# The last step of a graph layer reordered: gate products around the last filters, the second half's update gate last, its blend and stores by quarter

## The diff under test

Only the last step, which has no front, is changed. Its gate uses get a table of PSUM banks of their own, with the three front banks among them, since no front needs them there. TensorE runs GH of both halves, the hidden and message parts of R0 and IN0 ahead of the last filter product (C), and those of Z0 and R1 behind it; then the `xc` parts of R0, IN0, Z0 and R1, then IN1 whole, and Z1 whole as the last one. VectorE makes the last output sum in two halves by graphs, both new-state inputs and both differences before any blend, and handles the second half's blend and final add in two pieces of 256 columns. ScalarE does the Z1 sigmoid in two pieces. The transposes of the second half's second piece write a third bank. The last group's second half is stored in two transfers of one graph each.

```diff
         gate_bank = [gbk[0], gbk[1], cb[0], cb[1], cb[2], gbk[0], gbk[1], cb[0]]
+        last_bank = [fbk[2], gbk[0], gbk[1], fbk[0], fbk[1], cb[0], cb[1], fbk[2]]
+        last_order = (GH0, GH1, R0, IN0, Z0, R1, IN1, Z1)
         gate_raw_bank = {GX: gbk[0], GN: gbk[1], GH: cb[CV_AB % 3]}
...
+        def turned_bank(h, n):
+            return cb[2] if n else gbk[h]
+        def bank_of(use, last):
+            return last_bank[use] if last else gate_bank[use]
+        def halves(split):
+            return [slice(0, HALF // 2), slice(HALF // 2, HALF)] if split else [slice(0, HALF)]
+        def gates_until(gb, use, last):
+            return GATES * gb + (last_order.index(use) if last else use) + 1
         def ms_bank(n, nt):
...
                         .rearrange("p (b t c) -> p b t c", b=half, t=2),
+                    ).then_inc(out_stored[h], 16)
+            def store_last(at, g):
+                for n, (b, graphs_at_once, h) in enumerate(((0, 2, 0), (2, 1, 1), (3, 1, 1))):
+                    sp.wait_ge(out_ready, 2 * g + n + 1)
+                    sp.dma_start(
+                        o_groups[g][:, b:b + graphs_at_once],
+                        x_ring[:, bass.ds(at + 2 * b * P, 2 * graphs_at_once * P)]
+                        .rearrange("p (b t c) -> p b t c", b=graphs_at_once, t=2),
                     ).then_inc(out_stored[h], 16)
...
             step(groups // 2, 0, False, True, False)
-            store(slot(groups // 2 - 1, 1), groups - 1)
-            for h in range(2):
-                sp.wait_ge(out_stored[h], 16 * groups)
+            store_last(slot(groups // 2 - 1, 1), groups - 1)
+            sp.wait_ge(out_stored[0], 16 * groups)
+            sp.wait_ge(out_stored[1], 16 * (groups + 1))
...
-            def gate_state(gb, h):
-                act.wait_ge(gate_done, GATES * gb + (GH0, GH1)[h] + 1)
+            def gate_state(gb, h, last=False):
+                act.wait_ge(gate_done, gates_until(gb, (GH0, GH1)[h], last))
                 wait(act, u_ready, 2 * (gb - 1) + h + 1)
-                act.activation(gate[:, h, 2], gate_bank[(GH0, GH1)[h]][:], ACT.Identity,
+                act.activation(gate[:, h, 2], bank_of((GH0, GH1)[h], last)[:], ACT.Identity,
                                bias=nh_bias[:, 0:1]).then_inc(gh_ready, 1)
-            def gate_sigmoid(gb, h, k):
+            def gate_sigmoid(gb, h, k, last=False):
                 use = ((R0, Z0), (R1, Z1))[h][k]
-                act.wait_ge(gate_done, GATES * gb + use + 1)
+                act.wait_ge(gate_done, gates_until(gb, use, last))
                 wait(act, u_turned, 2 * (gb - 1) + h + 1)
-                act.activation(gate[:, h, k], gate_bank[use][:], ACT.Tanh, scale=0.5,
-                               bias=rz_bias[:, k:k + 1]).then_inc(rz_ready, 1)
+                for cols in halves(last and use == Z1):
+                    act.activation(gate[:, h, k, cols], bank_of(use, last)[:, cols], ACT.Tanh, scale=0.5,
+                                   bias=rz_bias[:, k:k + 1]).then_inc(rz_ready, 1)
...
-            def relu_conv(gb, h):
+            def relu_conv(gb, h, last=False):
                 wait(act, gate_done, GATES * gb)
-                act.wait_ge(y_ready, 2 * gb + 2)
+                act.wait_ge(y_ready, 2 * gb + 2 + (h if last else 0))
                 cols = slice(h * 512, (h + 1) * 512)
...
                 else:
-                    relu_conv(gb, 0)
-                    relu_conv(gb, 1)
-                    gate_state(gb, 0)
+                    gate_state(gb, 0, True)
+                    gate_state(gb, 1, True)
+                    relu_conv(gb, 0, True)
+                    relu_conv(gb, 1, True)
+                    gate_sigmoid(gb, 0, 0, True)
+                    gate_sigmoid(gb, 0, 1, True)
+                    gate_sigmoid(gb, 1, 0, True)
+                    new_state(gb, 0)
+                    new_state(gb, 1)
+                    gate_sigmoid(gb, 1, 1, True)
+                    return
                 if back:
...
                     gate_sigmoid(gb, 1, 1)
-                if not front:
-                    new_state(gb, 1)
...
-            def outputs(gb, l1):
+            def outputs(gb, l1, last=False):
                 kind = (CV_A, CV_C)[l1]
                 dve.wait_ge(conv_done, CONV * gb + kind + 1)
                 dve.wait_ge(q_res, 4 * gb + 3 + l1)
-                dve.tensor_tensor(phases(ysum, l1), by_phase(cb[kind % 3][:]), phases(ysum, l1),
-                                  ALU.add).then_inc(y_ready, 1)
+                for b in ((slice(0, GB // 2), slice(GB // 2, GB)) if last and l1 else (slice(0, GB),)):
+                    dve.tensor_tensor(phases(ysum, l1)[:, :, b], by_phase(cb[kind % 3][:])[:, :, b],
+                                      phases(ysum, l1)[:, :, b], ALU.add).then_inc(y_ready, 1)
...
-            def new_gate(gb, h):
+            def new_gate(gb, h, last=False):
+                use = (IN0, IN1)[h]
+                reset_gate(gb, h)
+                dve.wait_ge(gate_done, gates_until(gb, use, last))
+                dve.wait_ge(m_ready, 2 * gb + h + 1)
+                r = gate[:, h, 0]
+                dve.tensor_tensor(r, bank_of(use, last)[:], r, ALU.add).then_inc(q_ready, 1)
+            def reset_gate(gb, h):
                 dve.wait_ge(gh_ready, 2 * gb + h + 1)
                 dve.wait_ge(rz_ready, 4 * gb + 2 * h + 1)
                 r, gh = gate[:, h, 0], gate[:, h, 2]
                 dve.scalar_tensor_tensor(r, r, 1.0, gh, ALU.add, ALU.mult).then_inc(m_ready, 1)
-                dve.wait_ge(gate_done, GATES * gb + (IN0, IN1)[h] + 1)
-                dve.wait_ge(m_ready, 2 * gb + h + 1)
-                dve.tensor_tensor(r, gate_bank[(IN0, IN1)[h]][:], r, ALU.add).then_inc(q_ready, 1)
+            def from_new(h_before, gb, h):
+                dve.wait_ge(n_ready, 2 * gb + h + 1)
+                dve.tensor_tensor(gate[:, h, 2], h_before[:, h * HALF:(h + 1) * HALF], gate[:, h, 0],
+                                  ALU.subtract).then_inc(d_ready, 1)
+            def blend_last(gb, h):
+                dve.wait_ge(d_ready, 2 * gb + h + 1)
+                for n, cols in enumerate(halves(h == 1)):
+                    new, z, d = (gate[:, h, k, cols] for k in range(3))
+                    dve.wait_ge(rz_ready, 4 * gb + (2, 4)[h] + n)
+                    dve.scalar_tensor_tensor(d, z, 1.0, d, ALU.add, ALU.mult).then_inc(e_ready, 1)
+                    dve.wait_ge(e_ready, 2 * gb + h + n + 1)
+                    dve.scalar_tensor_tensor(z, d, 0.5, new, ALU.mult, ALU.add).then_inc(u_ready, 1)
+            def finish_last(at, gb, h):
+                for n, cols in enumerate(halves(h == 1)):
+                    dve.wait_ge(u_turned, 2 * gb + h + n + 1)
+                    first, size = h * HALF + cols.start, cols.stop - cols.start
+                    part = x_ring[:, bass.ds(at + first, size)]
+                    dve.tensor_tensor(part, turned_bank(h, n)[:, cols], part, ALU.add).then_inc(out_ready, 1)
...
                     x_arrived(it + par, 1 - par)
+                if not front:
+                    outputs(gb, 1, True)
+                    relu_conv_lo(gb, 0)
+                    relu_conv_lo(gb, 1)
+                    new_gate(gb, 0, True)
+                    new_gate(gb, 1, True)
+                    from_new(hT[1 - par], gb, 0)
+                    from_new(hT[1 - par], gb, 1)
+                    blend_last(gb, 0)
+                    blend_last(gb, 1)
+                    finish_last(slot(groups // 2 - 1, 1), gb, 0)
+                    finish_last(slot(groups // 2 - 1, 1), gb, 1)
+                    return
                 if back:
...
                     new_gate(gb, 1)
-                if not front:
-                    blend(hT[1 - par], gb, 1)
-                    finish(slot(groups // 2 - 1, 1), gb, 0)
-                    finish(slot(groups // 2 - 1, 1), gb, 1)
...
-            def gate_product(use, source, k, hi, lo, start, stop):
+            def gate_product(use, source, k, hi, lo, start, stop, last=False):
                 weights = slice(k * P, (k + 1) * P)
-                return products(gate_bank[use][:], [(gate_hi[:, source, weights], gate_lo[:, source, weights],
+                return products(bank_of(use, last)[:], [(gate_hi[:, source, weights], gate_lo[:, source, weights],
                                                      hi, lo)], start, stop)
-            def gate_state(par, gb, h):
+            def gate_state(par, gb, h, last=False):
                 cols = slice(h * HALF, (h + 1) * HALF)
                 gate_product((GH0, GH1)[h], GH, 2, hT_hi[par][:, cols], hT_lo[par][:, cols], True,
-                             True).then_inc(gate_done, 1)
-            def gate_start(par, use, k, h):
+                             True, last).then_inc(gate_done, 1)
+            def gate_start(par, use, k, h, last=False):
                 cols = slice(h * HALF, (h + 1) * HALF)
                 if k > 0:
```

(51 more changed lines are left out.)

## The computation

```python
h = jnp.maximum(_layernorm(x, axis=-1), 0.0)
# in the layer, with x = h:
x_conv = jnp.transpose(jax.nn.relu(h + xc), (0, 2, 1))      # h here: both convolutions of xc = x^T
x_nmp = jnp.einsum('bnm,bmd->bnd', A, msg)                  # A = exp(-dist) * mask
x_in = jnp.concatenate([x_conv, x_nmp], axis=-1)
gi = x_in @ w_ih.T + b_ih
gh = x @ w_hh.T + b_hh
r = jax.nn.sigmoid(gi_r + gh_r)
z = jax.nn.sigmoid(gi_z + gh_z)
nn_ = jnp.tanh(gi_n + r * gh_n)
return (1.0 - z) * nn_ + z * x                              # added to the input x outside
```

## The kernel as it stood

| | before |
|---|---|
| median of 3 runs | 354.23 us (353.98 to 354.73) |
| the profiled execution's own time | 353.83 us |
| span of its profile | 351.8 us |
| TensorE matmul busy | 320.8 us (91%) |
| VectorE busy | 256.6 us (73%) |
| ScalarE busy | 154.9 us (44%) |
| GpSimd busy | 117.6 us (33%) |
| mean granted TensorE clock | 0.982 |

### Its profile

How to read it: one execution, slowest core, us unless ns; L and a number is a source line. 1 busy time by engine, 2 the same in 40 slices (tenths; PEclk the granted TensorE clock), 3 DMA queues, 4 the chain that set the end, 5 groups by cost and what they waited for, 6 DMA issues and landing times.

```text
span 351.8 us, 6309 instructions
## 1 busy us (share of the span) xinstructions
PE 320.8 (91%) x2077; PEld 286.3 (81%) x2077; DVE 256.6 (73%) x552; ACT 154.9 (44%) x289; POOL 117.6 (33%) x92
## 2 busy tenths in 40 slices
PE   0475599999999999999999999999999999999992
PEld 0374599789987799789988899889988999789981
DVE  2669995798479866898379857898489847484344
ACT  1245714662355504752356505742457325560240
POOL 2209035620536033710635051710644052603200
PEclk9998699999999999999999999999999999999998
DMA  6733101040402122040303021031103020002002
GB/s 209 216 91 85 37 10 51 1 121 1 121 0 92 32 61 61 2 119 30 90 0 95 25 61 58 5 114 31 30 0 119 0 60 0 1 0 61 0 0 60
DMA packets 29031, 18.90 MB, mean 54 GB/s; under 512 B 3155, under 2 KB 28886, under 8 KB 28886
## 3 DMA queue, kind: packets, MB, share of 16 engines
q1 hardware_dynamic: 27718, 18.62, 17.9%
q10 hardware_dynamic: 1296, 0.07, 0.3%
HBM read 14.49 MB, written 4.19 MB: 53 GB/s over the span
## 4 chain that ended last, share of the span: by engine, by line
PE 68%; DVE 16%; issue 6%; ACT 4%; DMA 2%; ACTq 2%; DVEq 1%
PE conv_bank L1007 41%; PE gate_bank L1007 9%; PE front_bank L1094 5%; PE front_bank L1136 4%; PE front_bank L1007 2%; DMA bn<-in_L_gnn_bn_m 2%; DVE edge L854 2%; PE gate_bank L1174 2%; PE front_bank L1125 2%; ACT leaf_hi L571 2%; DVE scratch L885 2%; PE front_bank L1077 2%; DVE leaf_lo L686 1%; DVE stats L758 1%; DVE scratch L882 1%
## 5 line engine op out<-in xcount | busy, mean ns | idle before, releaser
L1007 PE MATMUL conv_bank<-leaf_hi,filt_hi 128*128 128x256 f32 x320 | 95.0, 297 | 5.2 <-DVE leaf_lo L686 4.2
L1007 PE MATMUL conv_bank<-leaf_lo,filt_hi 128*128 128x256 f32 x320 | 91.9, 287 | 0.0
L1007 PE MATMUL conv_bank<-leaf_hi,filt_lo 128*128 128x256 f32 x320 | 91.7, 287 | 0.0
L1007 PEld LDWEIGHTS conv_bank<-leaf_hi,filt_hi 128*128 128x128 f32 x320 | 61.2, 191 | 8.1 <-issue 6.4
L453 POOL TENSOR_TENSOR scratch<-hT,scratch 128x512 f32<-128x512 f32 x16 | 24.5, 1560 | 117.3 <-DVE scratch L797 117.3
L1007 PEld LDWEIGHTS conv_bank<-leaf_lo,filt_hi 128*128 128x128 f32 x320 | 61.1, 191 | 0.0
L1007 PEld LDWEIGHTS conv_bank<-leaf_hi,filt_lo 128*128 128x128 f32 x320 | 61.0, 190 | 0.0
L788 DVE SCALAR_TENSOR_TENSOR hT_lo<-front_bank,hT_hi 128x512 fp32r<-128x512 f32 x16 | 11.0, 690 | 35.4 <-ACT hT_hi L607 35.4
L537 ACT ACTIVATE scratch<-scratch,ih_bias 128x512 f32<-128x512 f32 x16 | 11.6, 725 | 42.1 <-DVE scratch L885 42.1
L1136 PE MATMUL front_bank<-edge,msg 128*128 128x256 f32 x128 | 28.9, 379 | 0.0
L468 POOL TENSOR_TENSOR sect<-Xe,sect 128x544 f32<-128x544 f32 x8 | 10.9, 1356 | 51.2 <-ACT sect L634 51.2
(11 more groups left out here) (157 smaller groups left out, 784.4 us busy)
## 6 DMA issues: line engine op xcount, KB each, us to landing
adj_sb<-in_adj SPq DMA_DIRECT2D x32, 256.0 KB, 2.9
x_ring<-in_x SPq DMA_DIRECT2D x8, 512.0 KB, 3.9
out<-x_ring SPq DMA_DIRECT2D x16, 256.0 KB, 2.3
scratch<-in_L_gnn_conv_w SPq DMA_DIRECT2D x1, 1088.0 KB, 7.4
edge<-in_L_gnn_w_ih SPq DMA_DIRECT2D x1, 384.0 KB, 7.8
edge<-in_L_gnn_w_hh SPq DMA_DIRECT2D x1, 192.0 KB, 5.7
edge<-in_L_gnn_conv_w ACTq DMA_DIRECT2D x1, 64.0 KB, 3.3
edge<-in_L_gnn_w_msg SPq DMA_DIRECT2D x1, 64.0 KB
```

Source lines behind the costliest of these rows:

```text
L1007: last = pe.matmul(out_ap, lhs, rhs, start=start and n == 0, stop=stop and n == len(terms) - 1)
```

## A guess before measuring

TensorE was taken to bound the kernel up to its last product, then VectorE the tail; 0.2 us from that tail plus 0.3 us from the smaller last store came off 354.23, giving 353.7 us, range 352.9 to 354.4 us.

## Measured

Run time stayed within half a per cent, down by 0.27%.

| | before | after |
|---|---|---|
| median | 354.54 us (353.98 to 355.84) | 353.61 us (353.14 to 354.28) |
| ratio, 95% interval | | 0.9973 (0.9962 to 0.9984) |
| the profiled execution's own time | 353.83 us | 353.24 us |
| span of its profile | 351.8 us | 351.1 us |

The change makes the kernel 0.27% faster: 0.96 us of 354.54, with an interval of 0.57 to 1.35 us. The median of before is that of the runs taken beside the changed kernel; the 354.23 us named ahead of the prediction were three runs.

A forecast was written before the change was run, and what follows sets the result against it.

The forecast's parts named there:

- The likeliest case named: Whole kernel: time the same as before, inside 0.2% (0.71 us); chance 0.56, against 0.36 faster and 0.08 slower.
- add and tanh leave the end: Last step, second half: with the update gate's nine products (2.1 us) last, about 1.45 us of add and tanh leaves the end.
- its two terms: End of the kernel: 0.2 us from VectorE's earlier finish plus 0.3 us from the smaller last store.
- TensorE's end stays: Last step: products are only reordered, so TensorE's end T should stay at 343.69 us.
- The strongest way to lose that the forecast named: TensorE stalls at the ReLU's first half, ready 3.8 us after the last filter, not 2.0: 354.7 us; slower, chance 0.08.
- VectorE as the new bound: Tail after TensorE's last product: VectorE takes over as the bound and ends at T + 4.95, only 0.2 us earlier.
- The nine operations after the difference: VectorE's tail: two blend operations and a final add (2.08 us), then six half operations (2.5 us), with 0.3 us of gaps.
- The smaller last store: Last output store: 128 KB instead of 256 KB, counted as 0.3 us off the end.
- the sum of 0.5 us: End of the kernel: 0.2 + 0.3 us off 354.23, giving 353.7 us.
- the 0.2 us foreseen for VectorE's tail: End of VectorE's work: T + 4.95 instead of T + 5.16, only 0.2 us earlier.

## Looking back

### Why the prediction was right, and which of its terms were not

The forecast of 353.7 us met the 353.61 us measured. It was 0.5 us off the 354.23 us of the first three runs of before, a ratio of 0.9985; the ratio measured against the runs beside the changed kernel was 0.9973 (0.9962 to 0.9984), so the time was met more closely than the gain. The likeliest case named, within 0.2%, was missed narrowly: 0.27%, though the interval, 0.16 to 0.38%, reaches to both sides of 0.2%. That add and tanh leave the end and VectorE takes over was foreseen; that the sum came out is partly luck, as its two terms show below.

**Main cause.** The second half's new-state input (IN1) is now made ahead of its update gate (Z1), so the add, the tanh and most of the difference that follow IN1, 2.2 us in a row, run under the nine products of Z1. Counted from the end of the last gate product, the first store of the tail is issued at 3.85 us instead of 4.36, and the span ends at 7.54 us instead of 8.07. With only that order put back, VectorE and ScalarE taking the uses in that order, the first store was issued at 4.54 us, the span ended at 8.24 us, and the ratio to before was 0.9994 (0.9978 to 1.001): the gain was gone, though banks, early products and the split in quarters were still in place. A first run of that order had its add queue behind another VectorE operation and ended later still, at 8.92 us, with a ratio of 1.0009 (0.9997 to 1.0021).

**TensorE's end stays: right.** The last product ended at 343.59 us instead of 343.68. That shift was there before the last step's gates: the transposes of the group before started their piece of the chain at 321.00 us instead of 321.09. The strongest way to lose that the forecast named, TensorE waiting for the rectified convolution branch (`xc`), did not come: the low part of its first half was ready near 336.6 us, 2.1 us behind the last filter product against 2.0 counted, and the products that use it began at 337.12.

**VectorE as the new bound: right in kind, too large in size.** The forecast put the last final add 4.95 us behind the last product, by whole durations and 0.3 us of gaps (its own terms add up to 4.98). It measured 4.48. Two errors partly cancel. The second half's difference ended 0.3 us behind the last product instead of 0.1: the add before it did not start at IN1's end, 341.49 us, but at 341.72, behind the product with the second half's reset gate (R1), which had waited for that gate's sigmoid. The nine operations after the difference took 4.18 us instead of 4.9. Their durations were as counted, 0.69 and 0.42 us. What was missed is that an operation which does not need the one before it starts while that one still runs: the row starts lie 0.61 us apart for two independent 512-column operations (343.20 and 343.81) and 0.72 apart where the second needs the first (343.81 and 344.53).

The Trainium skill has both sizes. Its page "VectorE: DVE Perf Modes", section "The TRN2 errata", gives the float32 addition of two tensors as (N + 151) / 0.96 ns, 691 ns for 512 columns and, as an estimate from it, 424 for 256; the rows of the changed kernel's blend, a like operation with two tensor inputs, agree with 692 and 425 ns. Its page "Vector Engine (DVE) Microarchitecture Reference", section "Measured stream behaviour on trn2", gives 1.0417 ns per column plus about 75 ns for queued operations, measured on integers, an estimate of 608 ns for 512 columns; the 0.61 us between starts agrees.

**The smaller last store, 0.3 us: wrong.** In the traces it was worth nothing: with the second half in a single 256 KB store the span ended at 7.56 us instead of 7.54. The forecast took the last final add as what ends the kernel and added a shorter transfer. In fact the 512 KB of the tail moved in a row in six of the seven kernels, whether cut in two or in three, at about 290 GB/s for 1.9 us, beginning 0.9 us after the first issue. From the first issue to the end of the span it was 3.69 to 3.72 us in those six, while from the last final add to that end it was anything from 2.83 to 3.08. So the first store set the end, and with it the first half's final add, 0.51 us earlier by the issue. That the sum of 0.5 us came out near the 0.53 in the trace is two errors of opposite sign: the 0.2 us foreseen for VectorE's tail was 0.51 at the first store, and the 0.3 us foreseen for the smaller store was 0.

**The split in quarters: no gain shown.** Without it the span ended at 7.29 us from the last product, 0.25 us earlier than with it, and the ratio was 0.9975 (0.9964 to 0.9987), not to be told from 0.9973. The four half blend operations took 1.59 us from start to start where two whole ones took 1.33, on the engine that bounds the tail. Moving the first half's final add between the half blends issued the first store 0.69 us earlier and ended the span 0.32 us earlier, although the last final add came 0.39 us later and the transfers now showed dips; its ratio, 0.9971 (0.9959 to 0.9983), cannot be told from 0.9973 either.

**What stays open.** The trace shows 0.53 us of gain between the last product and the end, plus 0.09 that was there before the step; the ratio's middle, 0.96 us, is larger, its interval of 0.57 to 1.35 us holds their sum. The spans of all runs on record speak for the smaller figure: 351.76 us in the mean of the 12 runs of the changed kernel, 352.34 and 352.26 in the 35 and 17 runs of before taken with the experiments, 0.5 to 0.6 us apart. Six of those 52 runs of before lasted over 3 us longer than their span, the others 1.75 to 2.13 longer; why is not known. With the old order put back the rest of the change brought no gain; whether the new order would bring it without the bank table and the early hidden and message products was not tried. The trace shows only that TensorE ran on without a stall.

### What to carry to other kernels

In the last step of a pipeline, end the matmul engine with the product that has the shortest chain behind it, and let the long chain run under that product. Then look for the next bound: work that used to hide under products can queue behind the end, and splitting it makes it longer if its engine is the bound. While the last stores here moved without a dip between them, the issue of the first one set the end, and cutting the last one smaller gave nothing.

### What the runs showed of the hardware

With the first half's add between the half blends, the last 128 KB store moved alone. It took 1.8 us from issue to landing, and 2.35 us from the end of the add that fed it to the end of the span; the engines moved data for about 0.5 us of that. The Trainium skill's page "DMA: Bandwidth & Descriptors", section "Anatomy of one DMA", gives about 2.0 us plus the bytes at 436 GB/s, fitted for another way of issuing: an estimate of 2.3 us, 0.5 us more than from issue to landing here, although the rate within the transfers was lower, about 290 GB/s.

The stretch ahead of the last step, the same code in all seven kernels, ended up to 1.1 us apart in their profiles (T from 343.37 to 344.46 us). Differences of some tenths of a us at the end could only be read from the last product on, not from spans.
